# Causal masks of sweep 2 by identity products on TensorE in place of key copies with pattern rows, with five first transfers on GpSimd

**Profile.** The page is one execution under the profiler, slowest core; times in us unless marked ns, Lnnn a source line. Parts: engine busy times, 40 slices in busy tenths (PEclk is TensorE's granted clock), DMA queues, the critical chain, the costliest instruction groups (busy, mean ns, idle before and its releaser), DMA issues.

```text
span 574.7 us, 12759 instructions
## 1 busy us (share of the span) xinstructions
PE 548.9 (96%) x4929; PEld 305.8 (53%) x4929; DVE 437.5 (76%) x940; ACT 378.0 (66%) x802; POOL 222.7 (39%) x507
## 2 busy tenths in 40 slices
PE   7868999999999999999999999999999999999897
PEld 6645555555545555655455555555445555453257
DVE  2356798888878889998898888979798988885012
ACT  2423216777768696786686786887685867666861
POOL 5415261524160858830254858710005143100602
PEclk8669899999999999999999999999999999998999
DMA  6522201100220012011200020002010000000000
GB/s 175 111 75 86 80 25 31 54 22 3 63 74 29 5 51 69 4 42 49 75 22 22 23 85 16 22 26 92 28 42 4 22 21 1 21 2 3 0 21 19
DMA packets 21679, 23.20 MB, mean 40 GB/s; under 512 B 2755, under 2 KB 19235, under 8 KB 21619
## 3 DMA queue, kind: packets, MB, share of 16 engines
q1 hardware_dynamic: 20931, 21.99, 12.7%
q10 hardware_dynamic: 592, 0.30, 0.2%
q0 software_dynamic: 96, 0.10, 0.1%
HBM read 14.09 MB, written 5.24 MB: 34 GB/s over the span
## 4 chain that ended last, share of the span: by engine, by line
PE 74%; ACT 9%; DVE 7%; DMA 4%; issue 2%; SPq 1%; POOL 1%; POOLq 0%; ACTq 0%; DVEq 0%
PE o_ps L846 23%; PE s1p L789 19%; PE st L824 14%; ACT probs L940 7%; DVE mx_pair L1093 5%; PE st L819 4%; PE s1p L792 4%; PE misc L719 4%; PE misc L714 1%; PE misc L749 1%; DMA q_sb<-q_parts_dram 1%; ACT z L917 1%; PE st L832 1%; DMA wkv<-in_w_kv 1%; DMA q_parts_dram<-q_parts 1%
## 5 line engine op out<-in xcount | busy, mean ns | idle before, releaser
L940 ACT ACTIVATE probs<-st 128x512 f32<-128x512 f32 (+1 forms) x608 | 305.4, 587 | 119.0 <-PE st L824 77.3
L1093 DVE TENSOR_REDUCE mx_pair<-s1p 128x1 f32<-128x512 f32 (+3 forms) x432 | 259.5, 661 | 39.1 <-PE s1p L792 20.1
L789 PE MATMUL s1p<-k_sb,q_sb 72*128 72x512 bf16 (+3 forms) x768 | 224.7, 331 | 7.3 <-ACT k_sb L908 2.6
L824 PE MATMUL st<-q_sb,k_sb 75*128 75x512 bf16 (+3 forms) x640 | 160.7, 317 | 3.8 <-ACT probs L940 2.2
L846 PE MATMUL o_ps<-probs,v_sb 128*32 128x512 f32 (+3 forms) x1536 | 145.4, 497 | 0.0
L1093 DVE TENSOR_REDUCE mx<-s1p 128x2 f32<-128x256 f32 (+2 forms) x192 | 103.9, 593 | 28.4 <-PE s1p L792 27.6
L789 PEld LDWEIGHTS s1p<-k_sb,q_sb 72*128 72x128 bf16 x768 | 73.5, 99 | 83.5 <-DVE mx_pair L1093 32.9
L792 PE MATMUL s1p<-ident,causal 128*128 128x128 bf16 x512 | 101.1, 222 | 0.0
L824 PEld LDWEIGHTS st<-q_sb,k_sb 75*128 75x128 bf16 x640 | 54.6, 98 | 51.2 <-ACT probs L940 19.1
L846 PEld LDWEIGHTS o_ps<-probs,v_sb 128*32 128x32 f32 x1536 | 40.5, 110 | 67.6 <-issue 60.2
L1152 POOL TENSOR_TENSOR halves<-halves 128x128 f32<-128x128 f32 (+4 forms) x190 | 56.0, 295 | 14.9
(11 more groups left out here) (116 smaller groups left out, 389.9 us busy)
## 6 DMA issues: line engine op xcount, KB each, us to landing
q_sb<-q_parts_dram SPq DMA_DIRECT2D x31, 288.0 KB
q_parts_dram<-q_parts SPq DMA_DIRECT2D x24, 128.0 KB
kd_sb<-k_sb SPq DMA_DIRECT2D x8, 288.0 KB
x_sb<-in_x SPq DMA_DIRECT2D x8, 256.0 KB, 6.9
out<-out_sb SPq DMA_DIRECT2D x8, 256.0 KB, 2.3
kd_sb<-in_k_causal SPq DMA_DIRECT2D x8, 140.0 KB
q_sb<-in_q_causal SPq DMA_DIRECT2D x8, 128.0 KB, 4.5
q_sb<-mT SPq DMA_DIRECT2D x14, 24.0 KB
```

The source lines that it names most:

```text
L789: last = mm(ps[:, e * width:(e + 1) * width], queries[:, h0 + e, at:at + P], k_sb[0:ROWS, b, lo:lo + width], start=True, stop=not diagonal)
L824: last = mm(ps[:, e * w:(e + 1) * w], k_sb[0:ROWS_MAX, b, P * ki:P * ki + P], q_sb[0:ROWS_MAX, slot, c, h0 + e, BLK - w:BLK], start=True, ...
L940: nc.scalar.activation(dst, src, ACT.Exp, scale=SCALE).then_inc(exp_done, 1)
L1093: v.tensor_reduce(dst, s1p[n % 3][:, 0:heads * width].rearrange("p (e w) -> p e w", e=heads), axis=AX.X, op=ALU.max, negate=True).then_inc ...
```

**Starting point.**

| | before |
|---|---|
| median of 3 runs, us | 577.39 |
| profiled execution, us | 576.54 |
| span of its profile, us | 574.7 |
| PE busy, us (share) | 548.9 (96%) |
| DVE busy | 437.5 (76%) |
| ACT busy | 378.0 (66%) |
| POOL busy | 222.7 (39%) |
| chain that ended last | PE 74%, ACT 9%, DVE 7%, DMA 4% |

**Computes.**

```python
def attn(x, Wc_down, Wq_up, Wkv_up, Wc_proj):
    latent = x @ Wc_down
    q = (latent @ Wq_up).reshape(Bsz, Tlen, 16, 8)
    kv = latent @ Wkv_up
    k, v = kv[..., :8], kv[..., 8:]
    att = jnp.einsum('bthd,bsd->bhts', q, k) / np.sqrt(8)
    att = jnp.where(tril, att, -jnp.inf)
    y = jnp.einsum('bhts,bsd->bthd', softmax(att), v).reshape(Bsz, Tlen, C)
    return y @ Wc_proj
...
x = x + 0.5 * ffn(layernorm(x))     # ffn: fft, product with w, real part of ifft, + bias
x = x + attn(layernorm(x))
x = x + 0.5 * ffn(layernorm(x))
```

**Patch.** A diagonal group of sweep 2 is no longer cut in two: each head gets one matmul of the group's whole width (512, 384, 256 or 128), and behind it one product of the identity with the 128 x 128 mask adds the mask to its first 128 queries, as sweep 1 does. That makes 512 such products, on 128 columns each. Tiles hold one head where the width is over 256, else two. The copies of the keys, the pattern rows and their transfers (8 + 8 + 8) are gone. The first block's nine transfers are now five on GpSimd and four on SyncE, none on ScalarE. The transposes of block 1's second layernorm (`z2T`, 1) stand in the start, ahead of the first keys' transposes (`kT`, 0).

```diff
 def s2_tiles():
     for s, (_, u, c, ki, w, first) in enumerate(GROUP):
-        if diagonal_group(s):
-            out.append((s, 0, GH, P, True))
-            w -= P
-        per = min(GH, BLK // w) if w else GH
-        if w:
-            out += [(s, h, per, w, False) for h in range(0, GH, per)]
+        per = 1 if w > 256 else 2
+        out += [(s, h, per) for h in range(0, GH, per)]
...
-    out += [("fill", 16), ("job", "kT", 0), ("post", "kT", 0)]
+    out += [("fill", 12), ("job", "z2T", 1), ("post", "z2T", 1), ("fill", 4), ("job", "kT", 0), ("post", "kT", 0)]
...
-        self.pe += per * (w / 2400 + .005)
+        self.pe += per * (w / 2400 + .005 + (.058 if ki >= 4 * c else 0))
...
-        self.chain(PRO_STEPS[6:], 1, self.pro_finished, 0.0)
+        self.chain(PRO_STEPS[7:], 1, self.pro_finished, .7)
...
-                if diagonal:
-                    if u % GROUPS == 0:
-                        pe.wait_ge(kd_loaded[2 * b + ki // TILES], 16 * 2)
-                    for f in range(FINES):
-                        at = first + FINE * f
-                        last = mm(ps[:, P * f:P * (f + 1)].rearrange("p (h t) -> p h t", h=GH),
-                                  kd_sb[0:ROWS_CAUSAL, f, b, P * ki:P * ki + P],
-                                  q_sb[0:ROWS_CAUSAL, slot, c, :, at:at + FINE], start=True, stop=True)
-                else:
-                    for e in range(per):
-                        last = mm(ps[:, e * w:(e + 1) * w], k_sb[0:ROWS_MAX, b, P * ki:P * ki + P],
-                                  q_sb[0:ROWS_MAX, slot, c, h0 + e, BLK - w:BLK], start=True, stop=True)
+                for e in range(per):
+                    last = mm(ps[:, e * w:(e + 1) * w], k_sb[0:ROWS_MAX, b, P * ki:P * ki + P],
+                              q_sb[0:ROWS_MAX, slot, c, h0 + e, first:BLK],
+                              start=True, stop=ki < 4 * c)
+                    if ki >= 4 * c:
+                        last = mm(ps[:, e * w:e * w + P], ident16[:, :], causal16[:, :],
+                                  start=False, stop=True)
...
-                    if key == 0:
-                        act.wait_ge(q_ready, 1)
-                        for b in (1, 2):
-                            row = HD * (PARTS * b + 2)
-                            nc.scalar.dma_start(q_sb[row:row + HD, 0, 0, :, :], q_parts[0][0:GH * HD, 2, :]
-                                                ).then_inc(q_direct, 16)
...
-                    pool.wait_ge(q1_ready, 1)
-                    for b in range(PARTS):
-                        row = HD * PARTS * b
-                        g.dma_start(q_sb[row:row + HD, 0, 0, :, :], q_parts[0][0:GH * HD, 0, :]).then_inc(q_first, 16)
+                    for a, b, made in ((0, 0, q1_ready), (0, 1, q1_ready), (0, 2, q1_ready), (2, 1, q_ready), (2, 2, q_ready)):
+                        pool.wait_ge(made, 1)
+                        row = HD * (PARTS * b + a)
+                        g.dma_start(q_sb[row:row + HD, 0, 0, :, :], q_parts[0][0:GH * HD, a, :]).then_inc(q_first, 16)
```

More of the change, by code:

```diff
@@ L21 @@
 ROWS_ALL = 96
-FINE = 32
-FINES = P // FINE
-ROWS_CAUSAL = ROWS_MAX + FINE
 NT = T // P
@@ L47, in constants @@
     return c.astype(np.float32)
[L50 to L54, removed]
-    for f in range(FINES):
-        late = np.arange(BLK)[None, :] % P > FINE * f + np.arange(FINE)[:, None]
-        keys[PARTS:, f, :] = np.where(late, hide, 0)
-    return queries.astype(np.uint16), keys.astype(np.uint16)
 def sweep1_tiles():
@@ L101 @@
 CHUNKS, GROUP = s2_groups()
-def diagonal_group(s):
-    return GROUP[s][3] >= TILES * GROUP[s][2]
 def s2_tiles():
@@ L317, in st_ready @@
             return None
-        s = ST[n][0]
+        s, h0, per = ST[n]
         _, u, c, ki, w, first = GROUP[s]
@@ L328, in run_st @@
         n = self.n_st
-        s, h0, per, w, diagonal = ST[n]
+        s, h0, per = ST[n]
+        _, u, c, ki, w, first = GROUP[s]
         self.items.append(("st", n))
-        self.pe += per * (w / 2400 + .005)
+        self.pe += per * (w / 2400 + .005 + (.058 if ki >= 4 * c else 0))
         slot = self.pv_end.get(s - PROBS, 0.0)
@@ L440, in build, with macaron_program @@
         return self.items
-def macaron_program(nc, x, w_down, w_q, w_kv, w_proj, w_real, w_imag, bias, consts,
-                    q_causal, k_causal, out):
+def macaron_program(nc, x, w_down, w_q, w_kv, w_proj, w_real, w_imag, bias, consts, out):
     f32, bf16 = mybir.dt.float32, mybir.dt.bfloat16
@@ L480, in macaron_program @@
         w_dq, w_dkv = sb("w_dq", [P, D]), sb("w_dkv", [P, 2 * HD])
-        q_sb = sb("q_sb", [ROWS_CAUSAL, SLOTS, 2, GH, BLK], bf16)
-        kd_sb = sb("kd_sb", [ROWS_CAUSAL, FINES, B, T], bf16)
+        q_sb = sb("q_sb", [ROWS_MAX, SLOTS, 2, GH, BLK], bf16)
         k_sb = sb("k_sb", [ROWS_ALL, B, T], bf16)
@@ L532, in macaron_program @@
         q_direct, q_stored, out_stored = sem("q_direct"), sem("q_stored"), sem("out_stored")
-        kd_loaded = [sem(f"kd_loaded{j}") for j in range(BLOCKS)]
-        q_causal_loaded = [sem(f"q_causal_loaded{n}") for n in range(SLOTS)]
         masks_ready, ones_ready, bias_ready = sem("masks_ready"), sem("ones_ready"), sem("bias_ready")
@@ L580, in load_x @@
                 sp.dma_start(x_sb[j][:, :, :], x_blk[j]).then_inc(x_loaded[j], 16)
[L582 to L601, removed]
             def store_q(j):
@@ L646, in _ @@
                              w_proj.rearrange("(g h d) c -> h g d c", g=GROUPS, h=GH)[h]).then_inc(wp_loaded, 16)
[L647 to L654, removed]
+            for j in range(2, BLOCKS):
                 load_x(j)
@@ L662, in _ @@
             store_q(0)
-            turn = 0
+            first, turn = True, 0
             for item in plan:
[L665 to L668, removed]
                 if item[0] != "sp":
@@ L674, in _ @@
                     load_q(item[2], item[3])
-                    if item[2:] == (1, 0):
-                        copy_keys(0)
                 elif item[1] == "max":
@@ L776, in sweep1 @@
                     if u == 0:
-                        pe.wait_ge(q_first, 16 * PARTS)
-                        pe.wait_ge(q_direct, 16 * PARTS * (PARTS - 1))
+                        pe.wait_ge(q_first, 16 * 5)
+                        pe.wait_ge(q_direct, 16 * 4)
                     else:
@@ L804, in scores @@
             def scores(n):
-                s, h0, per, w, diagonal = ST[n]
-                _, u, c, ki, _, first = GROUP[s]
+                s, h0, per = ST[n]
+                _, u, c, ki, w, first = GROUP[s]
                 b, slot = u // GROUPS, u % SLOTS
-                if ki == 0 and (n == 0 or ST[n - 1][0] != s):
+                if ki == 0 and h0 == 0:
                     pe.wait_ge(max_loaded[slot], max_count(u, c))
-                    if u < SLOTS and c == 0:
-                        pe.wait_ge(q_causal_loaded[slot], 16 * 2)
                 exp_until(n - 2)
                 ps = st[n % 3]
-                if diagonal:
-                    if u % GROUPS == 0:
-                        pe.wait_ge(kd_loaded[2 * b + ki // TILES], 16 * 2)
-                    for f in range(FINES):
-                        at = first + FINE * f
-                        last = mm(ps[:, P * f:P * (f + 1)].rearrange("p (h t) -> p h t", h=GH),
-                                  kd_sb[0:ROWS_CAUSAL, f, b, P * ki:P * ki + P],
-                                  q_sb[0:ROWS_CAUSAL, slot, c, :, at:at + FINE], start=True, stop=True)
-                else:
-                    for e in range(per):
-                        last = mm(ps[:, e * w:(e + 1) * w], k_sb[0:ROWS_MAX, b, P * ki:P * ki + P],
-                                  q_sb[0:ROWS_MAX, slot, c, h0 + e, BLK - w:BLK], start=True, stop=True)
+                for e in range(per):
[5 more added lines that the diff above has]
+                                  start=False, stop=True)
                 last.then_inc(st_ready, 1)
@@ L890, in post @@
                     if key == 2:
-                        act.wait_ge(q_first, 16 * PARTS)
-                        act.wait_ge(q_direct, 16 * PARTS * (PARTS - 1))
+                        act.wait_ge(q_first, 16 * 5)
+                        act.wait_ge(q_direct, 16 * 4)
                     copy(q_parts[m][:, 0, :], bank_[:, :]).then_inc(q1_ready, 1)
@@ L929, in _ @@
                     n = item[1]
-                    s, h0, per, w, diagonal = ST[n]
-                    if s >= PROBS and ST[n - 1][0] != s:
+                    s, h0, per = ST[n]
+                    w = GROUP[s][4]
+                    if h0 == 0 and s >= PROBS:
                         act.wait_ge(pv_done, s - PROBS + 1)
                     act.wait_ge(st_ready, n + 1)
[L934 to L940, removed]
+                    nc.scalar.activation(
+                        probs[:, s % PROBS, h0:h0 + per, 0:w],
+                        st[n % 3][:, 0:per * w].rearrange("p (e w) -> p e w", e=per),
```

(4 more changed lines are left out.)

**Effect.** Run time went up by 3.3%.

The changed kernel takes 595.87 us (median of 4 runs, 594.31 to 597.72), the kernel before 576.94 us (median of 4 runs): a ratio of 1.0329 with a 95% interval of 1.029 to 1.0367, or 18.9 us more.

What follows compares the result with a forecast made beforehand. The prediction took TensorE to bound the kernel from 100 to about 500 us. It summed 577.4 + 23.5 (products) - 3 (waits) + 1 (tiles) - 1 (start) to about 598 us and forecast 597, range 587 to 604.

Steps and rivals of the forecast that it cites:

- TensorE sets the pace from 100 to 500 us: From 100 to about 500 us TensorE paces the kernel: busy 98.76 us from 200 to 300 us, VectorE 87.54, ScalarE 76.63.
- The price, 0.056 us a product: Each of sweep 2's 512 identity products costs 0.056 us, as in sweep 1, about 29 us of TensorE work.
- only about 20 us of the full 28.7 would be seen: Of about 29 us for 512 products, 23.5 us count from 100 to 500 us, less 3 us for shrinking waits.
- The allowance of 3 us for short waits: From 100 to 500 us, TensorE's short waits for VectorE and ScalarE shrink as its load grows: 3 us off.
- products behind 500 us would cost nothing: One and a half to two of 16 units fall behind 500 us, where ScalarE paces sweep 2, and add no time.
- The count itself: Some 13 of 16 units, 416 products, lie where TensorE sets the pace, from 100 to about 500 us.
- warm products would give way before 100 us: The first of 16 units falls before 100 us, where warm products (152 between 60 and 100 us) give way.
- The start, 1 us gained: At the start transfers leave ScalarE and block 1 begins earlier, but first keys wait behind one more transpose: 1 us gained.
- One more tile per chunk, 1 us: Sweep 2 has one more tile per chunk of queries, 32 more exponentials; only those in the tail count, about 1 us.
- the removed key copies and pattern rows were not waited for: Nothing waited for the removed transfers, as the DMA share was 0.14 from 200 to 300 us.
- The strongest way to the other side: VectorE's and ScalarE's handoffs pace the middle, products sink into hidden gaps, the shorter start remains: about 574 us; faster, chance 0.03.

**Why the prediction was right, and which of its terms were off.**

The main cause of the 18.9 us, with 17.2 of them, is the 512 identity products, which TensorE, already the engine that sets the pace, runs on top of all it did before. With them taken out and all else left as changed, the kernel took 578.65 us against 595.87, and 577.29 for the kernel before beside it. With each of them issued twice it took 621.48 us.

- **That TensorE sets the pace from 100 to 500 us** held, apart from short waits. Doubling the products added 25.6 us at the same tiles, exponentials and order.
- **The price, 0.056 us a product, read from the distance between matmul starts in sweep 1,** held: with the exponentials and maxima cut to half width, so that TensorE hardly waits for their engines (8.9 us of weight-load waits from 100 to 500 us, without the products), the products made the difference between 555.69 and 583.86 us, 28.2 us or 0.055 each.
- **That only about 20 us of the full 28.7 would be seen** came out close, at 17.2 us, but both of its allowances were off, one too large and one too small. The prediction took out 5 us for products at the start and in the tail, and 3 us for short waits in the middle that shrink: 8 us. Measured, 11.0 us went unpaid by the medians (28.2 less 17.2), and 8.6 by the profiles.
- **The allowance of 3 us for short waits was too small.** Between the second and the 26th of the 32 copies out of `o_ps`, about 115 to 495 us, lie 384 products. They added 13.1 us, and 21.2 us once exponentials and maxima were at half width, so 8 us went unpaid there.
- **That products behind 500 us would cost nothing, as ScalarE paces sweep 2 there,** failed. The 84 products from the 26th copy on added 4.2 us, and as much with exponentials and maxima at half width. The count itself was right: 414 products stood between 100 and 500 us where the forecast had 416, but 18 ahead and 80 behind.
- **The waits, by the trace**: from 100 to 500 us TensorE's weight loads waited 52.4 us for maxima and exponentials without the products, 29.4 with them and 19.1 with them twice. TensorE thus fills with products part of what it waited before. These waits lie partly under the matmul ahead, so their fall of 23 us isn't time gained, and how the 8 us divide between VectorE and ScalarE wasn't tested.
- **That warm products would give way before 100 us** failed: between 60 and 100 us there were 152 before and 156 after. It hardly mattered, since only 18 products stand ahead of 100 us; from the first copy out of `o_ps` (about 64 us) to the second (about 115 us) 28 of them added 1.0 us.
- **The start, 1 us gained,** was small in the sum, and uncertain. The new start alone took 574.84 us, a ratio of 0.9959 (0.9937 to 0.998), a gain of 2.4 us; but the new masks with the old start took 596.48 us, which can't be told from the 595.87 with the new one.
- **One more tile per chunk, 1 us:** without the products the changed kernel took 578.65 us, 3.8 above the kernel before with the new start alone (574.84). In their profiled executions the stretch from the first copy of `o_ps` to the last reciprocal is 495.19 and 495.71 us, which shows no such loss. Whether the tiles cost 1 us or 4 stays open.
- **That the removed key copies and pattern rows were not waited for** fits: between the first copy of `o_ps` and the last reciprocal the kernel without the products, which has no such transfers, takes 495.19 us and the kernel before 495.66. A kernel that takes out only these transfers wasn't run.
- **The strongest way to the other side**, that handoffs of VectorE and ScalarE pace the middle and the products would sink in waits that make TensorE only look full, was true for 9 to 11 us of 28 and not for the rest.

The mechanism was right, and that the sum of 598 us (597 as the forecast) came so near 595.87 was partly luck. In the middle the products cost less than forecast: 384 of them at 0.056 us less 3 us would be 18.5 us, and it was 13.1. At both ends they cost some 5 us where the forecast had nothing. The rest of the change, nothing in the sum (1 us for tiles against 1 us for the start), left the kernel without the products 1.4 us above the kernel before beside it.

**What to carry to other kernels.**

A matmul added to a stream that sets the pace costs the distance from its start to the next one's (0.055 us for 128 columns here), less what it fills of the stream's short waits for buffers. The first additions were therefore cheaper than the next: 17 us for 512 products, then 26 us for as many again. So the price of an instruction group is measured in both directions, by taking it out and by doubling it; and to learn whether waits hid part of it, the same pair is timed with the other engines given less work, and both pairs are compared stage by stage between instructions that all kernels share. Here the total hid that one allowance was too small and the other wrong.

**What the runs showed of the hardware.**

A busy TensorE in the profile didn't tell these kernels apart: its share of the span was 96% in the kernel before, in the changed one, and in the two with exponentials and maxima of half width, though these lighter exponentials and maxima took 23.0 us off the kernel without the products (578.65 to 555.69) and 12.0 us off the one with them (595.87 to 583.86). The Trainium skill (Perfetto Trace Analysis, "Identifying the Most-Contended Engine") calls matmul busy time a poor measure of the distance to the roofline, as matmuls are pipelined, and names the weight loads' busy share as one to use; the traces agree on the first. The weight loads' share moved from 53% before to 54% after, with 136 more of them and 18.9 us more, and from 51% to 54% where the products alone came in, with 512 more. Their waits for VectorE and ScalarE moved more, from 52.4 to 29.4 us.

The start varied by itself. With the same instructions ahead of it, sweep 1's first matmul stood at 30.67 us in the changed kernel's profile (granted clock 0.93 in the first 25 us), and at 34.60 us with the products twice, which differ only later (0.80):

```profile
30.67 0.26 PE L729 MATMUL s1p<-k_sb,q_sb 72*128 72x128 bf16 x1 [1.34 <-DMA q_sb<-q_parts]
```

```profile
34.60 0.22 PE L729 MATMUL s1p<-k_sb,q_sb 72*128 72x128 bf16 x1 [2.35 <-DMA q_sb<-q_parts]
```

The kernel with the products taken out, which starts alike, had it at 33.06 us (0.73). These 4 us are more than the 2.4 that the new start brought, so a gain of a few us in the first 40 us isn't read from one trace.
